# Splitting each accumulating scatter of expert rows into a left and a right half of 128 columns

## The chip, the cores and the metric

The kernel runs on one core of one Trainium2 chip. The metric is the device time of one execution in microseconds. Before the change three runs took 217.54 to 218.09 us, median 217.8 us.

## What is computed

A graph layer over 625 nodes of 256 features: a message-passing branch and an attention branch are added to x, then a mixture of 8 experts is added, of which each node uses the best two. Only the last stage is touched by the change:

```python
probs = softmax(xf @ gate_w + gate_b)
top2_vals, top2_idx = top_k(probs, 2)
cw = zeros((N, 8)).at[arange(N)[:, None], top2_idx].add(top2_vals)
for e in range(8):
    h = gelu(xf @ w1[e] + b1[e])
    y = h @ w2[e] + b2[e]
    out = out + cw[:, e, None] * y
```

## The kernel before

The first two thirds compute both branches and end with a float32 sum `acc` that SP stores into the output tensor in HBM (line 401, semaphore `acc_stored`). Normalized rows also go to `x2n_rows` in HBM.

Each of the 625 nodes has two chosen experts, so there are 1250 pairs. VectorE sorts them by expert into tiles of 128 slots; a tile holds slots of one expert alone and may be partly empty. There are at most XTILES = 17 tiles, at least XTILES_MIN = 10; how many there are is in the register `n_tiles` (14 with these inputs, by the count of scatters). `token_i` names the row that each slot reads; `dest_i` names the output row that it adds to, or a number out of bounds where the slot is empty.

The expert stage works through the tiles in order, on five queues at once:

- POOL gathers the rows of a tile from `x2n_rows` with an indirect DMA (line 489), four tiles ahead (AHEAD), and scatters finished rows to the output with another indirect DMA that adds to what is there (line 505). In program order: four gathers, the load of `n_tiles` (line 498), and then for each g a gather of tile g+4 if g+4 < 17, and the scatter of tile g. From g = 10 on the scatter stands in an `If` (line 518).
- SP passes each gather's arrival on as a count (lines 404 to 406), and at the very end waits until all scatters have landed (lines 410 to 414).
- TensorE turns a tile (line 1317), multiplies it by the first weights (1323), turns the hidden rows (1331) and multiplies them by the second weights (1338).
- ScalarE applies gelu (line 655).
- VectorE copies between PSUM and SBUF. In its loop it does, in this order: the copies for TensorE (lines 1032, 1027), the copy of a gathered tile x of g+3 (line 1047, waits for the gather of tile g+3), the bias of y of tile g (line 1038), and the weighted y of tile g into `y_all` (line 1040), which increments `y_copied`. `y_all` has room for all tiles, so VectorE never waits for a scatter.

A node's two pairs can lie in two different tiles, and the scatters add to the same output row. So the scatters must not overlap: each waits for the landing of the one before, `pool.wait_ge(y_scattered, 16 * g)` on line 504. A scatter also waits for its rows, `pool.wait_ge(y_copied, g + 2)` on line 502.

The name that the profile prints for `y_all` is A_space, for `x_all` qkT, for `x_rows` gT.

Of the kernel before, what the change touches and what calls it, by code (L numbers as in the profile page):

```python
# [23 lines left out]
ALU = mybir.AluOpType  # L24
# [4 lines left out]
N = 625  # L29
H, D = 8, 32  # L30
C = 256
# [104 lines left out]
def graph_layer(nc, x, esrc, edst, ew, cst, cols, rows, wqkvT, wprojT, gw1, gw2, gatew, fw1, fw2, fb2, out):  # L136
    with ExitStack() as ctx:
        def sb(name, shape, dt=F32):
            return ctx.enter_context(nc.sbuf_tensor(name, shape, dt))

        def sem(name):
            return ctx.enter_context(nc.semaphore(name))
# [142 lines left out]
        dest_i = sb("dest_i", [128, XTILES], I32)  # L285
# [7 lines left out]
        y_all = A_space[:, 0:XTILES * C]  # L293
# [19 lines left out]
        x2n_stored, acc_stored, y_scattered, all_scattered = (  # L313
            sem(n) for n in ("x2n_stored", "acc_stored", "y_scattered", "all_scattered"))
# [23 lines left out]
        mix_ps, mix_added = sem("mix_ps"), sem("mix_added")  # L338
        x2n_ready, x2T_ps, x2T_ready = sem("x2n_ready"), sem("x2T_ps"), sem("x2T_ready")
        gate_ps, logits_ready, exp_ready = sem("gate_ps"), sem("logits_ready"), sem("exp_ready")  # L340
        y_taken, fb2_in = sem("y_taken"), sem("fb2_in")
        sel_ready, rank_ps, place_ready, slots_ps, tokens_ready, dest_ready, meta_ready = (
            sem(n) for n in ("sel_ready", "rank_ps", "place_ready", "slots_ps", "tokens_ready", "dest_ready", "meta_ready"))
# [13 lines left out]
        @block.sync  # L357
        def _(sp):
            def rows_of_x(t0, t1, p0, p1):
                return x[t0 * R:t1 * R, :].rearrange("(t p) c -> p t c", p=R)[p0:p1]  # L360

            sp.dma_start(x_sb[0:EVEN, 0:1, :], rows_of_x(0, 1, 0, EVEN)).then_inc(x_even[0], 16)
            sp.dma_start(x_sb[EVEN:R, 0:1, :], rows_of_x(0, 1, EVEN, R)).then_inc(x_odd[0], 16)
            sp.dma_start(x_sb[0:EVEN, 1:3, :], rows_of_x(1, 3, 0, EVEN)).then_inc(x_even[1], 16)
            sp.dma_start(x_sb[EVEN:R, 1:5, :], rows_of_x(1, 5, EVEN, R)).then_inc(x_odd[1], 16)
            sp.dma_start(x_sb[0:EVEN, 3:5, :], rows_of_x(3, 5, 0, EVEN)).then_inc(x_even[2], 16)
            for k in range(KC):
                sp.dma_start(wqkv_sb[:, k, :], wqkvT[k * 128:(k + 1) * 128, :]).then_inc(wqkv_in[k], 16)
            sp.dma_start(rows_sb[:, ROW_BQKV:ROW_BQKV + 2 * C], rows[ROW_BQKV:ROW_BQKV + 2 * C].partition_broadcast(128)).then_inc(bias_in, 16)
            sp.dma_start(src_i[:, :], esrc[:, :]).then_inc(edges_in, 16)  # L370
            sp.dma_start(dst_i[:, :], edst[:, :]).then_inc(edges_in, 16)
            sp.dma_start(cst_sb[:, CST_IOTA:CST_DST], cst[:, CST_IOTA:CST_DST]).then_inc(keys_in, 16)
            sp.dma_start(w_sb[:, :], ew[:, :]).then_inc(weights_in, 16)
            sp.wait_ge(qkv_ps, 1)
            sp.dma_start(bv_col[:, :], rows[ROW_BQKV + 2 * C:ROW_BPROJ].rearrange("(m p) -> p m", p=128),
                         allow_slow_non_contiguous=True).then_inc(bv_in, 16)
            sp.dma_start(rows_sb[:, ROW_BPROJ:ROWS], rows[ROW_BPROJ:ROWS].partition_broadcast(128)).then_inc(rows_in, 16)
            sp.dma_start(cst_sb[:, CST_DST:CSTS], cst[:, CST_DST:CSTS]).then_inc(cst_in, 16)
            sp.dma_start(cols_sb[:, :], cols[:, :]).then_inc(cols_in, 16)
            for dst, src in ((wproj_sb, wprojT), (gw1_sb, gw1), (gw2_sb, gw2), (gatew_sb, gatew)):  # L380
                sp.dma_start(dst[:, :, :], src.rearrange("(k p) n -> p k n", p=128)).then_inc(wsmall_in, 16)

            def expert(e):
                sp.dma_start(arena[:, e * EXPERT:e * EXPERT + KC * HID].rearrange("p (k n) -> p k n", k=KC),
                             fw1[e].rearrange("(k p) n -> p k n", p=128)).then_inc(fw_in, 16)
                sp.dma_start(arena[:, e * EXPERT + KC * HID:(e + 1) * EXPERT].rearrange("p (k n) -> p k n", k=MC),
                             fw2[e].rearrange("(k p) n -> p k n", p=128)).then_inc(fw_in, 16)

            expert(0)
            expert(1)  # L390
            sp.wait_ge(adj_ready, 1)
            sp.wait_ge(pv_done, BURSTS)
            for e in range(2, NX):
                expert(e)


            for t in range(NT):
                sp.wait_ge(x2n_ready, t + 1)
                sp.dma_start(x2n_rows[t * R:(t + 1) * R, :], x2n[:, t, :]).then_inc(x2n_stored, 16)
            sp.wait_ge(mix_added, NT)  # L400
            sp.dma_start(out.rearrange("(t p) c -> p t c", p=R), acc[:, :, :]).then_inc(acc_stored, 16)
            sp.dma_start(fb2_sb[:, :], fb2.rearrange("e c -> (e c)").partition_broadcast(128)).then_inc(fb2_in, 16)

            for g in range(XTILES):
                sp.wait_ge(tile_in[g], 16)
                sp.sem_inc(tiles_here, 1)  # L406
            sp.sem_inc(tiles_here, 2)


            sp.wait_ge(meta_ready, 1)  # L410
            n_tiles = sp.value_load(meta_i[0:1, XTILES:XTILES + 1], min_val=XTILES_MIN, max_val=XTILES)
            sp.wait_ge(y_scattered, n_tiles * 16)
            sp.sem_inc(all_scattered, 1)
            sp.wait_ge(all_scattered, 1)


        @block.gpsimd
        def _(pool):
# [79 lines left out]
            n_tiles = pool.value_load(meta_i[0:1, XTILES:XTILES + 1], min_val=XTILES_MIN, max_val=XTILES)  # L498

            def scatter(g):  # L500

                pool.wait_ge(y_copied, g + 2)
                if g:
                    pool.wait_ge(y_scattered, 16 * g)
                nc.gpsimd.indirect_dma_start(  # L505
                    out=out[:, :], out_offset=bass.IndirectOffsetOnAxis(ap=dest_i[:, g:g + 1], axis=0),
                    in_=y_all[:, g * C:(g + 1) * C], in_offset=None, bounds_check=N - 1, oob_is_err=False,
                    compute_op=ALU.add).then_inc(y_scattered, 16)

            pool.wait_ge(acc_stored, 16)  # L510

            for g in range(XTILES):
                if g + AHEAD < XTILES:
                    gather(g + AHEAD)
                if g < XTILES_MIN:
                    scatter(g)
                else:
                    with pool.If(n_tiles > g):
                        scatter(g)
# [887 lines left out]
```

## Time and profile before

| what | value |
|---|---|
| median of three runs | 217.8 us |
| the profiled execution | 218.33 us |
| span of that execution, first to last instruction | 216.4 us |
| mean granted TensorE clock | 0.934 |
| busy: PE, DVE, ACT, POOL | 83%, 61%, 43%, 30% of the span |

The expert stage takes the last third, from about 136 us. Lines named in the views are those of the kernel. A row of POOL for an indirect DMA covers POOL's own work on it; the landing of its data is told apart, as a time from the start of that row. POOLq and SPq are the queues that hand instructions to the engines. PE is TensorE, DVE is VectorE, ACT is ScalarE.

### The profile page before, as it was taken

To read this page: it belongs to the slowest core of one execution; us is meant where nothing else is said; L and a number is where in the kernel's file an instruction comes from. 1 tells how busy PE (TensorE), PEld (TensorE's weight loads), DVE (VectorE), ACT (ScalarE), POOL (GpSimd) and SP (SyncE) were. 2 spreads that over 40 slices of the span, in tenths; PEclk is the share of its full clock that TensorE was granted. 3 is DMA by queue.
4 is the path that set the end of the run, shared out by engine and by line. 5 is a ranking of instruction groups with operands and counts; after the bars stand their busy time and mean duration, and the time that the engine had idled before them with its cause. 6 is when DMAs were issued, how large, how long until landed. Compare 5 with 4: busy or idle time off the path is not lost.

```text
span 216.4 us, 4231 instructions
## 1 busy us (share of the span) xinstructions
PE 179.8 (83%) x1340; PEld 113.8 (53%) x1341; DVE 132.4 (61%) x384; ACT 92.1 (43%) x190; POOL 65.1 (30%) x76
## 2 busy tenths in 40 slices
PE   3979969998996989999696549689999999998530
PEld 2555424664563655577475445336677676665320
DVE  2776779989999795515647848533454554444420
ACT  3335473756473666101230330205774775465200
POOL 0188888000000000000000000620456564555632
PEclk9999988999999999999999855859999999999995
DMA  5829600000000000399900137220311342232430
GB/s 131 270 68 361 223 0 0 3 0 5 3 0 3 3 2 3 104 321 374 355 12 2 47 114 259 64 73 0 48 34 32 50 62 40 59 48 41 57 51 6
DMA packets 14457, 18.00 MB, mean 83 GB/s; under 512 B 2454, under 2 KB 11211, under 8 KB 14315
## 3 DMA queue, kind: packets, MB, share of 16 engines
q1 hardware_dynamic: 11323, 14.22, 19.9%
q0 software_dynamic: 2832, 3.51, 9.3%
q8 instruction: 9, 0.15, 0.3%
q10 hardware_dynamic: 288, 0.07, 0.1%
q14 instruction: 5, 0.04, 0.1%
HBM read 15.24 MB, written 3.12 MB: 85 GB/s over the span
## 4 chain that ended last, share of the span: by engine, by line
PE 28%; DMA 28%; DVE 26%; issue 11%; ACT 4%; POOL 1%; SPq 1%; POOLq 0%; DVEq 0%
DMA out_dram<-A_space,dest_i 22%; PE ps L1158 7%; DVE arena L761 4%; PE ps L1227 4%; PE ps L1213 4%; PE ps L1141 4%; DVE arena L752 3%; PE ps L1323 3%; DVE arena L747 2%; DMA x2n_rows<-y 2%; PE ps L1122 2%; DMA x_sb<-x_dram 2%; DMA gT<-x2n_rows,token_i 2%; DVE ss L795 2%; ACT yT L561 1%
## 5 line engine op out<-in xcount | busy, mean ns | idle before, releaser
L573 ACT ACTIVATE arena<-ps,ones_c 125x626 f32<-125x626 f32 x40 | 29.3, 783 | 18.6 <-PE ps L1141 18.4
L505 POOL DMA_INDIRECT out_dram<-A_space,dest_i x14 | 22.2, 1587 | 32.9 <-DMA out_dram<-A_space,dest_i 22.9
L1338 PE MATMUL ps<-arena,hT_uT 128*128 x112 | 27.2, 385 | 4.0 <-DVE y_rows L1038 4.0
L655 ACT ACTIVATE hT_uT<-ps,cols_sb 128x128 f32<-128x128 f32 x56 | 16.0, 369 | 31.0 <-PE ps L1331 31.0
L1323 PE MATMUL ps<-arena,yT 128*128 x56 | 28.3, 631 | 0.7 <-DVE yT L1027 0.7
L489 POOL DMA_INDIRECT gT<-x2n_rows,token_i x1 | 1.3, 1297 | 87.2 <-DVE token_i L1002 87.2
L1338 PEld LDWEIGHTS ps<-arena,hT_uT 128*128 128x128 f32 x112 | 20.2, 190 | 7.6 <-issue 5.2
L761 DVE TENSOR_TENSOR arena<-arena,w 128x630 f16<-128x630 f16 (+1 forms) x48 | 21.4, 487 | 0.0
L650 ACT ACT_TABLE_LOAD x13 | 16.7, 1283 | 10.2 <-issue 9.5
L1141 PE MATMUL ps<-qkT 32*125 32x313 f32 x160 | 18.5, 481 | 2.0 <-ACT arena L573 2.0
L489 POOL DMA_INDIRECT qkT<-x2n_rows,token_i x16 | 15.7, 984 | 4.9 <-issue 4.9
L1158 PE MATMUL ps<-arena,v 125*32 125x314 f32 x160 | 15.1, 448 | 2.4 <-DVE yT L810 2.4
L1122 PEld LDWEIGHTS ps<-arena 128*128 128x128 f16 x324 | 13.6, 98 | 5.4 <-issue 4.9
L1032 DVE COPY hT_uT<-ps 128x512 f32<-128x512 f32 x14 | 9.7, 692 | 10.3 <-PE ps L1323 10.1
L1122 PE MATMUL ps<-arena 128*128 128x90 f16 x324 | 15.1, 204 | 0.9 <-DVE arena L761 0.9
L1158 PE MATMUL ps<-arena,ones_r 125*32 125x320 f32 x160 | 15.1, 448 | 0.0
L752 DVE TENSOR_TENSOR arena<-iota,srow 128x896 f16<-128x896 f16 (+1 forms) x24 | 14.7, 614 | 0.0
L1323 PEld LDWEIGHTS ps<-arena,yT 128*128 128x128 f32 x56 | 10.0, 200 | 8.6 <-issue 8.6
L1091 PE MATMUL ps<-wqkv_sb,xnT 128*125 128x512 f32 (+1 forms) x40 | 13.8, 488 | 0.2 <-ACT xnT L536 0.2
L1047 DVE COPY gT<-qkT 128x256 f32 (+1 forms) x15 | 4.7, 312 | 14.2 <-SPq L406 14.1
L747 DVE TENSOR_TENSOR arena<-iota,key 128x630 f16<-128x630 f16 (+1 forms) x24 | 12.2, 506 | 1.4 <-PE ps L1122 1.4
L1038 DVE TENSOR_TENSOR y_rows<-ps,qk_space 128x256 f32<-128x256 f32 x14 | 5.9, 424 | 11.2 <-issue 6.8
(198 smaller groups left out, 274.0 us busy)
## 6 DMA issues: line engine op xcount, KB each, us to landing
arena<-fw_dram SPq DMA_DIRECT2D x16, 512.0 KB, 8.0
qk_space<-fb_dram SPq DMA_DIRECT2D x1, 1024.0 KB, 11.8
wqkv_sb<-wqkvT_dram SPq DMA_DIRECT2D x2, 384.0 KB, 5.2
x2n_rows<-y SPq DMA_DIRECT2D x5, 125.0 KB
out_dram<-acc SPq DMA_DIRECT2D x1, 625.0 KB
gw_sb<-gw_dram SPq DMA_DIRECT2D x2, 256.0 KB, 5.2
x_sb<-x_dram SPq DMA_DIRECT2D x2, 224.0 KB, 4.1
cst_sb<-cst_dram SPq DMA_DIRECT2D x1, 433.0 KB, 5.7
```

The costliest lines, as they stand in the source:

```text
L489: nc.gpsimd.indirect_dma_start(out=x_all[:, g * C:(g + 1) * C] if g else x_rows[:, :], out_offset=None, in_=x2n_rows[:, :], in_offset=bass ...
L505: nc.gpsimd.indirect_dma_start(out=out[:, :], out_offset=bass.IndirectOffsetOnAxis(ap=dest_i[:, g:g + 1], axis=0), in_=y_all[:, g * C:(g + ...
L573: nc.scalar.activation(P[:, n % SLOTS, :, 0:HALF], ps[0:R, b:b + 2, 0:HALF], ACT.Square, bias=ones_c[0:R, 0:1]).then_inc(squares_ready, 1)
L650: nc.scalar.activation(warm[:, 0:1], eps_c[:, :], ACT.Gelu).then_inc(warmed, 1)
L747: nc.vector.tensor_tensor(pairs(oh_key[:, g, 0:count], KEYS), iota16[:, 0:KEYS].rearrange("p (k j) -> p k j", j=2).unsqueeze(1) .to_broadc ...
L752: nc.vector.tensor_tensor(pairs(oh_src[:, g, 0:count], 128), iota16[:, :].rearrange("p (k j) -> p k j", j=2).unsqueeze(1) .to_broadcast([1 ...
L761: last = nc.vector.tensor_tensor(pairs(oh_dst[:, g, part, 0:count], KEYS), pairs(oh_key[:, g, 0:count], KEYS), w2[:, part, tiles, :].unsqu ...
L1122: last = nc.tensor.matmul(ps[:, bank, at:at + KEYS], oh_src[:, g, q, :], oh_dst[:, g, part, q, :], start=(g == 0 and q == 0 and part == 0) ...
L1141: last = nc.tensor.matmul(ps[0:R, 2 * pair + i, 0:HALF], kT[j * D:(j + 1) * D, m, kt * R:(kt + 1) * R], qT[j * D:(j + 1) * D, m, a * HALF: ...
L1158: last = nc.tensor.matmul(ps[j * D:(j + 1) * D, bank, 0:width], left, P[:, (2 * b + j // 2) % SLOTS, j % 2, 0:width], start=(kt == 0), sto ...
L1323: last = nc.tensor.matmul(ps[:, 0, 0:HID], xT_t[:, k, :], arena[:, bass.ds(e * EXPERT + k * HID, HID)], start=(k == 0), stop=(k == KC - 1))
L1338: last = nc.tensor.matmul(ps[:, 3, 0:C], hT_t[:, m, :], arena[:, bass.ds(e * EXPERT + (KC * HID + m * C), C)], start=(m == 0), stop=(m == ...
```

## The change

Each scatter becomes two indirect DMAs in a row on POOL, with the same indices. The first adds columns 0 to 127 of the 128 rows, the second columns 128 to 255 (`element_offset` moves the destination by 128 elements). The first waits for and increments `y_scattered`, the second a new semaphore `right_scattered`. Halves of different sides never touch the same bytes. SP waits for both at the end.

```diff
@@ -338,6 +338,7 @@
+        right_scattered = sem("right_scattered")
@@ -411,7 +412,9 @@
             n_tiles = sp.value_load(meta_i[0:1, XTILES:XTILES + 1], min_val=XTILES_MIN, max_val=XTILES)
             sp.wait_ge(y_scattered, n_tiles * 16)
             sp.sem_inc(all_scattered, 1)
-            sp.wait_ge(all_scattered, 1)
+            sp.wait_ge(right_scattered, n_tiles * 16)
+            sp.sem_inc(all_scattered, 1)
+            sp.wait_ge(all_scattered, 2)
@@ -500,12 +503,14 @@
                 pool.wait_ge(y_copied, g + 2)
-                if g:
-                    pool.wait_ge(y_scattered, 16 * g)
-                nc.gpsimd.indirect_dma_start(
-                    out=out[:, :], out_offset=bass.IndirectOffsetOnAxis(ap=dest_i[:, g:g + 1], axis=0),
-                    in_=y_all[:, g * C:(g + 1) * C], in_offset=None, bounds_check=N - 1, oob_is_err=False,
-                    compute_op=ALU.add).then_inc(y_scattered, 16)
+                for half, landed in enumerate((y_scattered, right_scattered)):
+                    if g:
+                        pool.wait_ge(landed, 16 * g)
+                    nc.gpsimd.indirect_dma_start(
+                        out=out[:, :], out_offset=bass.IndirectOffsetOnAxis(ap=dest_i[:, g:g + 1], axis=0),
+                        element_offset=half * 128,
+                        in_=y_all[:, g * C + half * 128:g * C + (half + 1) * 128], in_offset=None, bounds_check=N - 1,
+                        oob_is_err=False, compute_op=ALU.add).then_inc(landed, 16)
```

## Rows read from the trace of the kernel before

**Rows 1.** The page: its heading, and the chain that ended last, by line.
```profile
span 216.4 us, 4231 instructions
DMA out_dram<-A_space,dest_i 22%; PE ps L1158 7%; DVE arena L761 4%; PE ps L1227 4%; PE ps L1213 4%; PE ps L1141 4%; DVE arena L752 3%; PE ps L1323 3%; DVE arena L747 2%; DMA x2n_rows<-y 2%; PE ps L1122 2%; DMA x_sb<-x_dram 2%; DMA gT<-x2n_rows,token_i 2%; DVE ss L795 2%; ACT yT L561 1%
```

**Rows 2.** The chain in order of time: start us, us, what; one period.
```profile
152.61 3.84 DMA out_dram<-A_space,dest_i
...
156.47 0.02 POOLq L504
...
157.33 3.72 DMA out_dram<-A_space,dest_i
```

**Rows 3.** POOL's timeline: start us, us, engine, line, operation, tiles [idle before].
```profile
152.61 1.64 POOL L505 DMA_INDIRECT out_dram<-A_space,dest_i  x1 [10.07 <-DVE A_space L1040]
154.55 1.00 POOL L489 DMA_INDIRECT qkT<-x2n_rows,token_i  x1 [0.31 <-issue]
...
186.25 0.99 POOL L489 DMA_INDIRECT qkT<-x2n_rows,token_i  x1 [0.30 <-issue]
...
190.78 0.99 POOL L489 DMA_INDIRECT qkT<-x2n_rows,token_i  x1 [0.30 <-issue]
193.64 1.59 POOL L505 DMA_INDIRECT out_dram<-A_space,dest_i  x1 [1.87 <-DMA out_dram<-A_space,dest_i]
...
200.18 0.98 POOL L489 DMA_INDIRECT qkT<-x2n_rows,token_i  x1 [0.31 <-issue]
...
207.40 1.59 POOL L505 DMA_INDIRECT out_dram<-A_space,dest_i  x1 [1.65 <-DMA out_dram<-A_space,dest_i]
211.72 1.57 POOL L505 DMA_INDIRECT out_dram<-A_space,dest_i  x1 [2.73 <-DMA out_dram<-A_space,dest_i]
```

**Rows 4.** Line 505 alone: durations in ns min/median/max, and landings.
```profile
L505 POOL DMA_INDIRECT out_dram<-A_space,dest_i x14: 1567/1586/1641, 152.6 to 211.7; - x14
...
DMA to landing us min/median/max: 3.1/3.7/3.9
```

**Rows 5.** Line 489 alone: the gathers.
```profile
L489 POOL DMA_INDIRECT qkT<-x2n_rows,token_i x16: 942/988/1048, 137.8 to 204.8; - x16
...
DMA to landing us min/median/max: 2.7/3.1/3.9
```

**Rows 6.** Line 498 alone, and the fourth gather in POOL's timeline.
```profile
L498 POOLq TENSOR_LOAD <-meta_i x1: 485/485/485, 136.2 to 136.2; - x1
...
140.35 0.95 POOL L489 DMA_INDIRECT qkT<-x2n_rows,token_i  x1 [0.30 <-issue]
```

**Rows 7.** The chain of waits ahead of the scatter of 207.40.
```profile
207.18 0.03 POOLq L518
```

**Rows 8.** VectorE's timeline: copies of x (1047) and of y (1040).
```profile
190.98 0.35 DVE L1040 TENSOR_SCALAR A_space<-y_rows,slot_w 128x256 f32 x1 [0.16 <-DVE y_rows L1038]
194.60 0.29 DVE L1047 COPY gT<-qkT 128x256 f32 x1 [2.19 <-SPq L406]
196.18 0.45 DVE L1040 TENSOR_SCALAR A_space<-y_rows,slot_w 128x256 f32 x1 [0.16 <-DVE y_rows L1038]
...
205.59 0.35 DVE L1040 TENSOR_SCALAR A_space<-y_rows,slot_w 128x256 f32 x1 [0.16 <-DVE y_rows L1038]
```

**Rows 9.** TensorE's timeline: the turn of h in two tiles.
```profile
150.45 0.60 PE L1331 MATMUL ps<-cst_sb,hT_uT 128*128 128x128 f32 x4
...
154.55 0.60 PE L1331 MATMUL ps<-cst_sb,hT_uT 128*128 128x128 f32 x4
```

**Rows 10.** Line 413 alone: SP's event after the last landing.
```profile
L413 SPq EVENT_SEMAPHORE  x1: 17/17/17, 214.8 to 214.8; - x1
```

**Rows 11.** Busy time by stretch; the last two columns: DMA share, GB/s.
```profile
193.60:195.20 1.60, 1.60 (x6) 0.58 (x4) 0.29 (x1) 1.53 (x5) 1.56 (x1) 1.00 0.03 10
...
195.80:197.10 1.30, 0.93 (x4) 0.86 (x5) 1.14 (x3) 0.50 (x2) 0.72 (x1) 1.00 0.66 70
...
214.00:214.50 0.50, 0.00 (x0) 0.00 (x0) 0.00 (x0) 0.00 (x0) 0.00 (x0) 0.50 0.41 44
```

## The prediction

> **What bounds the kernel now.** I read four views in this order. The page's heading and its chain by line [rows 1] come first: the transfer of expert rows from A_space to the output, issued on line 505, holds 22% of the chain that ended last, far more than any other single line. The chain of waits in order of time [rows 2] then shows the repeating unit. A scatter starts on POOL, lands 3.84 us later at 156.45, POOL's queue passes its wait on y_scattered, handles the instruction, and the next scatter starts at 157.33: 0.88 us from landing to start. This repeats 13 times for 14 scatters. From 152.61 on no compute engine stands in the chain: TensorE makes a tile of expert rows every 4.10 us as long as its inputs are there (the turn of h starts at 150.45 and 154.55 [rows 9]), while the scatters start at 152.61 and, 12 tiles later, at 207.40 [rows 3]: 54.79 / 12 = 4.57 us a tile. The thirteenth step, with no gather in it, takes 211.72 - 207.40 = 4.32 us.
>
> The second reading is POOL's own timetable. A scatter occupies POOL for 1.59 us (1567 to 1641 ns) out of the 3.7 us to landing [rows 4], the gather behind it for 0.99 us [rows 5], and there are 0.30 us ahead of a gather that waits for nothing: 154.55 is 0.30 after 152.61 + 1.64 [rows 3]. So one tile needs 1.59 + 0.30 + 0.99 + 0.30 = 3.18 us of POOL. Of the 4.57 us, 1.39 us are real room. The kernel is bound by one chain of landings, with POOL only 1.39 us behind it.
>
> **What the change takes away.** Only the wait of one half for the landing of the other. The left half of tile g+1 still waits for the left half of tile g. What can shorten that step is the smaller transfer. Its bound: the last scatter, started at 211.72, is seen as landed at 214.8 [rows 3, 10], 3.1 us, against 3.7 in the median. Its packets moved 0.5 us x 44 GB/s = 22 KB in the stretch where they are densest; those of the scatter started at 193.64 moved 1.3 us x 70 GB/s = 91 KB [rows 11]. So fewer rows and bytes are worth 0 to 0.6 us of a landing, and half of the bytes at an equal number of rows less than that; I take 0.1.
>
> **What it adds.** One more DMA_INDIRECT on POOL per tile. The trace has none with 512-byte rows, so its cost is bounded by two rows: from above by the present scatter, 1.59 us, which has the same 128 indices, the same bounds test and the same addition; from below by the gather, 0.99 us, which also names 128 rows of 1 KB but neither adds nor tests [rows 4, 5]. Below nothing it can't go: it is an instruction more. I take 1.59. A scatter's time hardly depends on how many of its rows are real: the last one, with few, has 1.57 at 211.72, the first 1.64 at 152.61 [rows 3]. So the time belongs to the list of 128 and to the kind of operation, and a half has both unchanged. Nor does VectorE disturb it: the copy of x on line 1047 at 194.60 lies inside the scatter of 193.64, which takes 1.59 like the others [rows 3, 8].
>
> The gap ahead of the second half has two bounds as well: 0.30 us, as ahead of a gather, or 0.88 us, as behind a landing. It depends on whether POOL's queue goes on to the next instruction while POOL still works. Two rows say it does. The load of n_tiles on line 498, which stands behind four gathers in program order, ran at 136.2, while the fourth of these gathers started at 140.35 [rows 6]. And the branch of line 518, behind the scatter, ran at 207.18, before that scatter started at 207.40 [rows 3, 7]. So the 0.88 us is paid only when the semaphore comes late. The right half's semaphore, 16 g of tile g-1, has been there for long (its successor starts 5.07 us after it, it lands 3.1 to 3.9 after its start, and the queue's share of the 0.88 fits between). I take 0.30.
>
> **The new period.** POOL per tile: left 1.59 + 0.30, right 1.59 + 0.30, gather 0.99 + 0.30 = 5.07 us. The left chain needs only 3.6 + 0.88 = 4.5 us, so landings no longer bind; POOL does. Twelve tiles: 12 x (5.07 - 4.57) = +6.0 us. Put differently, 1.89 us go into a room of 1.39.
>
> **The last step.** There is no gather between tiles 12 and 13, so POOL needs 3.78 us and the landing 3.44 + 0.88 = 4.32, as now: nothing, or -0.1 with the smaller half. Then the right half of tile 13 starts 1.89 us behind the left; its semaphore (right half of tile 12) allows exactly that. +1.9 us. SP's two extra instructions at the end are events of 17 ns like the one on line 413 [rows 10]; nothing is queued behind them: 0.
>
> **The loop through the gathers.** Behind POOL's new instruction is queued the gather of tile g+4, and for it waits the copy of x on line 1047, ahead of the copy of y (g+1) in VectorE's order. So a scatter of tile g+1 must also wait for that gather. Now it has room; then: gather at G, left half g at G + 1.29, left half g+1 at G + 6.36 by POOL. From the rows: the gather at 190.78 gives the copy of x at 194.60 and rows of y done at 196.18 + 0.45 = 196.63 [rows 3, 8], 5.85 us, and with 0.88 it is 6.73: 0.37 late. The one before gave 190.98 + 0.35 - 186.25 = 5.08 [rows 3, 8], with 0.88 it is 5.96: early enough. Only the last three gathers are of the slow kind (the last of them: 205.59 + 0.35 - 200.18 = 5.76 [rows 3, 8]), and since each gather stands ahead of the delayed half in the queue, the delays don't add up: +0.4 us. The expert's own pace of 4.10 us is hidden under 5.07; if POOL's time did not exist, it would be the floor.
>
> **Sum.** 6.0 + 1.9 + 0.4 - 0.1 = +8.2 us on a span of 216.4 [rows 1]. The profiled execution took 218.33, 0.5 above the median of 217.8; the sum goes to both alike: 226.5 for the profiled one, 226.0 for the median.
>
> **Rivals.**
>
> (a) A half costs POOL less, and the change gains. If generation goes with bytes or is as light as a gather's, 0.99 us, POOL needs 3 x 1.29 = 3.87 us per tile and no longer binds. The next floor is the gather loop: left half g-1, two gaps of 1.29 to the gather, then about 5.0 + 0.88 to left half g+1: 8.46 for two tiles, 4.23 each. That gives 12 x (4.23 - 4.57) = -4.1, +0.4 for the last gathers, -0.4 for the last step (landing without generation 3.7 - 1.59 = 2.1; 2.1 + 0.99 + 0.88 = 3.97 in place of 4.32), +1.3 for the last right half: -2.8, so 215.0. It decides from a half of about 1.28 us: there POOL's 4.45 saves 1.4 and the last right half costs 1.6. For it: the two kinds of instruction differ by 0.6 us, so something beyond the list of indices does cost. Against: they differ in kind at equal bytes, and the scatter with few real rows is no cheaper.
>
> (b) Generation is nearly free for POOL and a landing is all transfer and receipt. Then a left half would take 2.1 us, the chain 2.1 + 0.88 = 3.0, and TensorE's 4.10 us would be the pace [rows 9]: 12 x (4.10 - 4.57) = -5.6, -1.3 for the last step, +0.3 for the last right half: -6.6, so 211.2. For it: a POOL row might overlap the packets of its own DMA. Against: while the scatter of 193.64 holds POOL, the DMA engines are 0.03 busy; they are 0.66 busy from 195.80 on [rows 11]. The packets wait for the whole generation.
>
> The Trainium skill, "DMA: Bandwidth & Descriptors", section "Anatomy of one DMA — SWDGE (gpsimd) path", states this rule: descriptor generation is "small, variable", and most of a fixed 2 us is the write receipt. By that rule, the trace does not agree, since 1.59 of 3.7 us are POOL's.
>
> (c) The queue can't run ahead past a wait. Then both halves pay 0.88: 1.59 + 0.88 + 1.59 + 0.30 + 0.99 + 0.88 = 6.23, and 12 x 1.66 + 2.5 = +22.4: 240. For it: every scatter in the trace shows 0.88 us. Against: each of them really had a late semaphore, and [rows 6, 7].
>
> (d) Gathers land later behind two scatters. They show 2.7 to 3.9 us [rows 5]; with 3.9 for all, the loop gives 3.78 + 3.9 + 2.03 + 0.88 = 10.59 for two tiles, 5.30 each: 12 x 0.73 + 1.9 = +10.7, 228.5. The 2.03 is 196.63 - 194.60, from the copy of x to rows of y done.
>
> (e) VectorE's copy disturbs POOL's generation. Now that POOL would be the bound, a copy of 0.29 us under a half would lengthen each tile by as much: 13 x 0.29 = 3.8 more, 229.8. Against it is the undisturbed scatter of 193.64 [rows 3, 8]. The Trainium skill, "SBUF — State Buffer", section "SBUF: two separate sides", has this rule: a VectorE copy from SBUF to SBUF locks GpSimd out while it generates descriptors. By that rule, the trace does not agree.
>
> (f) The chains don't part: if both halves in fact waited for each other, a tile would hold two landings, 2 x 4.5 = 9.0 us: 13 x (9.0 - 4.57) + 4.5 = +62, 280. The diff gives each its semaphore, so this has next to no chance.
>
> **How the numbers follow.** Forecast 226.0 with 0.75; (a) 0.08; (b) 0.02; (c) and (f) together 0.05; (d) 0.08; (e) 0.02. Faster by over 0.3% comes from (b) and most of (a): 0.09; within 0.3% (about what a measurement of this kernel can tell from no change) from (a) near its point of 1.28 us: 0.01; slower 0.90. The range takes in the forecast with a half as short as 1.45 us (24 + 1 gaps of POOL, 25 x 0.14 = 3.5 less: 222.5) and, above, (d) and (e): 222.5 to 230.0. It leaves out (a), (b), (c) and (f).
>
> **What would show it.** In the profile after: 28 scatters on POOL of 1.55 to 1.64 us each (step one); a gap of 0.30 us ahead of the right half and ahead of the left half behind a gather (step two); left halves every 5.07 us; POOL busy from 152.6 to the end with no share of the chain left for landings except at the last step; the last right half 1.9 us behind the last left. TensorE should be idle about 1 us a tile. The prediction is wrong if a half shows near 1 us, or if gaps of 0.9 us stand ahead of halves whose semaphore had come.

## The result, and the profile after

| | before | after |
|---|---|---|
| median of four runs each | 217.94 us | 227.99 us |
| profiled execution | 218.33 us | 226.92 us |
| its span | 216.4 us | 224.8 us |
| first scatter starts, in that span | 152.61 | 151.94 |
| from there to the end of the span | 63.8 us | 72.9 us |

The change made the kernel slower: ratio 1.0423, 95% interval [1.0374, 1.0473]. Taken again in five more rounds it was 1.0383 [1.0329, 1.0436]. The last line of the table is the one to compare, because the time ahead of the first scatter differs from run to run in both kernels. From there on the loss is 9.1 us, and 9.1 / 217.9 is 4.2%.

From the page of the kernel after: the heading, the chain by line, and the group of the scatters (line 505 before, 509 now).

```profile
span 224.8 us, 4260 instructions
...
POOL out_dram L509 7%; PE ps L1163 7%; DMA out_dram<-A_space,dest_i 7%; DVE arena L766 4%; DMA qkT<-x2n_rows,token_i 4%; PE ps L1232 4%; PE ps L1218 4%; PE ps L1146 4%; DVE arena L757 3%; PE ps L1328 2%; PE ps L1343 2%; DVE arena L752 2%; DMA x2n_rows<-y 2%; PE ps L1127 2%; DMA x_sb<-x_dram 2%
...
L509 POOL DMA_INDIRECT out_dram<-A_space,dest_i x28 | 43.9, 1566 | 18.4 <-DVE A_space L1045 10.3
```

In [rows 1] the scatters' transfers held 22% of the chain. Now they hold 7%, and POOL's own work on line 509 has appeared with another 7%. So most of the chain has left the landings. The prediction had expected no share for them except at the last step, and the page still shows 7% for scatters and 4% for gathers. The scatters' share is mostly one of right halves, as here in the chain in order of time:

```profile
158.96 3.04 DMA out_dram<-A_space,dest_i
```

This right half lands at 162.00, just ahead of the left half that starts at 162.13, but in the code that left half waits for the landing of the left half before it. That one started at 157.07, and no half takes more than 3.3 us. So the view names what ended last beside it, and not what it waited for. The gathers' share is taken up under the gather loop below.

POOL's timeline after, which answers to [rows 3]: the first two tiles, two starts near the end, and the last two tiles.

```profile
151.94 1.64 POOL L509 DMA_INDIRECT out_dram<-A_space,dest_i  x1 [9.37 <-DVE A_space L1045]
153.88 1.56 POOL L509 DMA_INDIRECT out_dram<-A_space,dest_i  x1 [0.31 <-issue]
155.75 1.02 POOL L492 DMA_INDIRECT qkT<-x2n_rows,token_i  x1 [0.30 <-issue]
157.07 1.58 POOL L509 DMA_INDIRECT out_dram<-A_space,dest_i  x1 [0.30 <-issue]
158.96 1.55 POOL L509 DMA_INDIRECT out_dram<-A_space,dest_i  x1 [0.30 <-issue]
...
206.51 1.02 POOL L492 DMA_INDIRECT qkT<-x2n_rows,token_i  x1 [0.31 <-issue]
208.03 1.58 POOL L509 DMA_INDIRECT out_dram<-A_space,dest_i  x1 [0.50 <-DMA out_dram<-A_space,dest_i]
...
213.09 1.58 POOL L509 DMA_INDIRECT out_dram<-A_space,dest_i  x1 [0.30 <-issue]
214.97 1.55 POOL L509 DMA_INDIRECT out_dram<-A_space,dest_i  x1 [0.30 <-issue]
217.45 1.55 POOL L509 DMA_INDIRECT out_dram<-A_space,dest_i  x1 [0.93 <-DVE A_space L1045]
219.31 1.55 POOL L509 DMA_INDIRECT out_dram<-A_space,dest_i  x1 [0.30 <-issue]
```

Read the brackets: ahead of nearly every instruction POOL idles 0.30 us, whatever kind it is, and no more. Only three left halves behind the first idle longer: 0.34, 0.50 and 0.93 us. Otherwise POOL works without a pause that it could avoid. From the left half at 151.94 to the one at 213.09 are 12 tiles: 61.15 us, 5.10 each, against 4.57 before. The 0.50 ahead of 208.03 is one of two places where a left half came clearly late; the other is the last tile. The view puts the 0.50 down to a landing, but VectorE's row shows what it waited for:

```profile
206.89 0.35 DVE L1045 TENSOR_SCALAR A_space<-y_rows,slot_w 128x256 f32 x1 [0.16 <-DVE y_rows L1043]
...
216.31 0.35 DVE L1045 TENSOR_SCALAR A_space<-y_rows,slot_w 128x256 f32 x1 [0.16 <-DVE y_rows L1043]
```

Both left halves start 0.79 us behind the end of the copy of their rows (207.24 and 216.66).

Lines 509 and 492 alone in the kernel after, which answer to [rows 4, 5]: durations in ns (min/median/max), and times to landing.

```profile
L509 POOL DMA_INDIRECT out_dram<-A_space,dest_i x28: 1552/1557/1642, 151.9 to 219.3; - x28
...
DMA to landing us min/median/max: 2.9/3.2/3.3
```
```profile
L492 POOL DMA_INDIRECT qkT<-x2n_rows,token_i x16: 946/1020/1069, 137.8 to 211.8; - x16
...
DMA to landing us min/median/max: 2.7/3.1/3.7
```

A half takes POOL 1557 ns in the median where a whole scatter took 1586. It lands after 3.2 us where the whole one needed 3.7.

### The profile page after: what moved, and what is told of

It is laid out like the page before. It is cut to its first block, busy times and chain, and to the rows that moved or that the text cites. A ratio compares the mean times of both kernels' runs of the same rounds, so it can differ in the third digit from the quotient of the medians.

```text
span 224.8 us, 4260 instructions
## 1 busy us (share of the span) xinstructions
PE 181.5 (81%) x1340; PEld 113.6 (51%) x1341; DVE 132.3 (59%) x384; ACT 91.9 (41%) x190; POOL 87.2 (39%) x90
## 4 chain that ended last, share of the span: by engine, by line
PE 29%; DVE 26%; DMA 16%; issue 12%; POOL 9%; ACT 3%; DVEq 1%; POOLq 1%; SPq 1%
POOL out_dram L509 7%; PE ps L1163 7%; DMA out_dram<-A_space,dest_i 7%; DVE arena L766 4%; DMA qkT<-x2n_rows,token_i 4%; PE ps L1232 4%; PE ps L1218 4%; PE ps L1146 4%; DVE arena L757 3%; PE ps L1328 2%; PE ps L1343 2%; DVE arena L752 2%; DMA x2n_rows<-y 2%; PE ps L1127 2%; DMA x_sb<-x_dram 2%
## 5 line engine op out<-in xcount | busy, mean ns | idle before, releaser
L509 POOL DMA_INDIRECT out_dram<-A_space,dest_i x28 | 43.9, 1566 | 18.4 <-DVE A_space L1045 10.3
L1343 PE MATMUL ps<-arena,hT_uT 128*128 x112 | 29.1, 406 | 8.3 <-DVE y_rows L1043 8.3
L1343 PEld LDWEIGHTS ps<-arena,hT_uT 128*128 128x128 f32 x112 | 21.1, 198 | 13.2 <-issue 10.6
L492 POOL DMA_INDIRECT qkT<-x2n_rows,token_i x16 | 16.2, 1009 | 4.9 <-issue 3.7
```

The source lines that it names most:

```text
L492: nc.gpsimd.indirect_dma_start(out=x_all[:, g * C:(g + 1) * C] if g else x_rows[:, :], out_offset=None, in_=x2n_rows[:, :], in_offset=bass ...
L509: nc.gpsimd.indirect_dma_start(out=out[:, :], out_offset=bass.IndirectOffsetOnAxis(ap=dest_i[:, g:g + 1], axis=0), element_offset=half * 1 ...
L1343: last = nc.tensor.matmul(ps[:, 3, 0:C], hT_t[:, m, :], arena[:, bass.ds(e * EXPERT + (KC * HID + m * C), C)], start=(m == 0), stop=(m == ...
```

## The experiments

Times on the chip of these comparisons: the kernel before had a median of 219.07 us in the first four and 219.22 in the second four, which ran on the same chip. Every ratio is against those runs.

### Filling TensorE's idle time

```diff
                 down(g, expert_of(g))
+                keep_warm(4)
```

> The kernel after the change, with four idle 128x313 matmuls per tile behind the second expert product, so that TensorE's idle time (about 1 us a tile) is filled in part. Everything computed is unchanged. Theory A: the 2 us by which the measured median (228.0) lies above the sum (226.0) come from TensorE's granted clock, which in the profiled run had fallen to half by the last tile (its eight matmuls on the second weights took 3.60 us, 1.99 before) and in the longer runs fell earlier; then this kernel gives about 226.5, with the clock at 1.00 in every tile up to the last and little spread. Theory B: the spread has another cause; then the median stays at 227.5 to 228.5 with the same spread. Theory C: idle matmuls stand in the way of real ones: over 229.

Measured: 228.63 us, ratio 1.0413 [1.0363, 1.0462]. That is no faster than the split kernel without idle matmuls, so theory A's 226.5 did not come; it is 0.1 above theory B's range and below theory C's 229. TensorE in the profile after and in this one, last product of the last tile:

```profile
211.98 3.60 PE L1343 MATMUL ps<-arena,hT_uT 128*128 x8 [2.67 <-DVE y_rows L1043]
```
```profile
213.79 3.65 PE L1343 MATMUL ps<-arena,hT_uT 128*128 x8 [2.15 <-DVE y_rows L1043]
```

The granted clock in these 3.6 us is 0.53 in both, which is the lower level of 1.2 GHz for nearly all of the time; in the kernel before the same product takes 1.99 us at 1.00. TensorE had waited 2.67 and 2.15 us ahead of it, and 2.22 before. So the idle matmuls did not hold up the clock where theory A wanted it held, and the run does not tell what a higher clock would be worth. The slow product makes the last tile's rows late, and so the last left half waits for VectorE (0.93 ahead of 217.45), not for a landing. But that step takes 4.36 us, against 4.32 before, so it costs next to nothing more. The difference between executions lies elsewhere: here the first scatter starts at 153.58, in the profile after at 151.94. From there to the end are 73.1 and 72.9 us. The part that the change touches repeats within 0.3 us, with the slow last product in both. So the spread lies ahead of it, which is theory B's case; its cause stays open.

### Spare gathers on POOL

The kernel before, with n = 1 or 2 gathers more per tile (13 or 26 in all), each into one of four buffers in turn, with a semaphore of its own:

```diff
                 if g + AHEAD < XTILES:
                     gather(g + AHEAD)
+                    for i in range(n):
+                        spare(n * g + i)
```

> The kernel before, with one spare gather of 128 rows per tile behind the gather of each of the steps 0 to 12, into a buffer that nobody reads. Theory A (POOL's room: 4.57 us a tile, 3.18 in use): a spare gather takes 0.99 + 0.30 = 1.29 us of POOL and fits into 1.39: 217.9, no change within 0.5 us; scatters stay 4.57 us apart. Theory B (more indirect DMAs in flight slow the landings, which is what made the split kernel slower): landings of scatters grow above 3.7 us and the time is 2 us or more above the kernel before.

> The kernel before, with two spare gathers per tile instead of one. Theory A: POOL needs 3.18 + 2.58 = 5.76 us a tile, 1.19 more than the chain of landings: 12 x 1.19 = +14.3, so about 232, with 0.30 us gaps throughout on POOL. Theory B (landings): the rise from none to one spare and from one to two are alike. Theory C (a queue that doesn't run ahead past a wait): 0.58 us more a tile, 239.

Measured: one spare 220.04 us, ratio 1.0053 [1.0013, 1.0092]; two spares 235.28 us, ratio 1.0717 [1.0658, 1.0775]. POOL's timeline, one tile with one spare and one with two:

```profile
172.38 1.62 POOL L506 DMA_INDIRECT out_dram<-A_space,dest_i  x1 [0.55 <-issue]
174.31 1.07 POOL L490 DMA_INDIRECT qkT<-x2n_rows,token_i  x1 [0.31 <-issue]
175.68 0.95 POOL L516 DMA_INDIRECT xnT<-x2n_rows,token_i  x1 [0.30 <-issue]
177.09 1.61 POOL L506 DMA_INDIRECT out_dram<-A_space,dest_i  x1 [0.46 <-issue]
```
```profile
176.76 1.63 POOL L506 DMA_INDIRECT out_dram<-A_space,dest_i  x1 [0.30 <-issue]
178.69 0.99 POOL L490 DMA_INDIRECT qkT<-x2n_rows,token_i  x1 [0.30 <-issue]
179.98 0.95 POOL L516 DMA_INDIRECT xnT<-x2n_rows,token_i  x1 [0.30 <-issue]
181.24 0.95 POOL L516 DMA_INDIRECT xnT<-x2n_rows,token_i  x1 [0.30 <-issue]
182.49 1.61 POOL L506 DMA_INDIRECT out_dram<-A_space,dest_i  x1 [0.30 <-issue]
```

With one spare the scatter still idles 0.55 or 0.46: a little room is left, the tiles are 4.62 us apart (154.16 to 209.56), 0.05 more than before. With two there are 0.30 everywhere and 182.49 - 176.76 = 5.73 us a tile. That is theory A: 1.29 us fit into the room of 1.39, 2.58 do not. The first spare costs 1 us, the second some 15; theory B wanted them alike, and a queue that stops at a wait (theory C) would have shown 0.88. Landings of scatters, which theory B wanted longer, took 3.8 us in the median with one spare and 3.7 with two.

But theory A had promised no change for one spare, and there is one of 0.5%; with two it had promised 14.3 us, and there are 16.2. In the trace with one spare the stretch from the first scatter to the end is 65.5 us, 1.7 more than before: 0.6 in the twelve tiles, 0.3 in the last step, and 0.8 in POOL's drain at the end, to which a section below comes. With two spares the drain is 1.9 us longer than before, which is what theory A lacked.

### The left half alone

The right 128 columns of the expert sum are left out.

```diff
-                    in_=y_all[:, g * C:(g + 1) * C], in_offset=None, bounds_check=N - 1, oob_is_err=False,
+                    in_=y_all[:, g * C:g * C + 128], in_offset=None, bounds_check=N - 1, oob_is_err=False,
```

> The kernel before, with scatters of columns 0 to 127 alone: the right 128 columns of the expert sum are left out. It is the change without its second instruction. Theory A: generation stays at 1.56 us, the landing is 3.2 us as for the halves in the split kernel, plus 0.88 for the queue: 4.08 us a tile; TensorE's pace of 4.10 and the gather loop then bind: 12 x (4.15 - 4.57) = -5.0, last step -0.3, so 212.5. Theory B (a landing doesn't depend on bytes): 3.6 + 0.88 = 4.5 a tile, 216.5 to 217.5.

Measured: 212.55 us, ratio 0.9698 [0.9643, 0.9754]. Line 505 alone:

```profile
L505 POOL DMA_INDIRECT out_dram<-A_space,dest_i x14: 1567/1586/1641, 152.9 to 206.4; - x14
its engine sat idle before it (us, times) until:
  DVE A_space L1040: 18.6, 8
  DMA out_dram<-A_space,dest_i: 8.6, 6
...
DMA to landing us min/median/max: 2.9/3.2/3.3
```

This is the change without its second DMA per tile. That the time is theory A's to 0.05 us is in part luck: theory A counted 5.3 us off 217.8, and measured are 6.5 off 219.07. The trace has 57.9 us from the first scatter to the end, 5.9 less than before. Two things are read here. POOL's time for a scatter of 512-byte rows is 1586 ns, to the nanosecond that of 1 KB rows in [rows 4]: halving the bytes takes nothing off it. (That it would go by the number of indices is not shown, as every scatter here names 128.) And the landing is 3.2 us in place of 3.7, so a tile takes 4.13 us instead of 4.57. That is close to TensorE's own pace of 4.10: of the 13 scatters behind the first, seven now wait for their rows and six for a landing.

### The drain at the end

The time from the first scatter to the end grew by 9.1 us, and the steps between starts account for only 8.3 of it (67.4 us from the first start to the last, 59.1 before). SP saw the last landing at 222.3, but the span ends at 224.8, 2.5 us later; before, 214.8 and 216.4, 1.6 us. What ends last is POOL's own drain. In order: the row of the kernel before, the one after, two spares, and the experiment of this section (line 137 alone: count, duration in ns, start):

```profile
L137 POOLq DRAIN  x1: 4129/4129/4129, 212.0 to 212.0; - x1
```
```profile
L137 POOLq DRAIN  x1: 5429/5429/5429, 219.2 to 219.2; - x1
```
```profile
L137 POOLq DRAIN  x1: 6019/6019/6019, 227.4 to 227.4; - x1
```
```profile
L137 POOLq DRAIN  x1: 6199/6199/6199, 212.0 to 212.0; - x1
```

Before, the drain ends at 216.1, 2.8 us after the last generation is over (211.72 + 1.57 = 213.3). Set against the number of indirect DMAs in the program this gives 2.8 us for 31, 3.7 for 44 (one spare), 3.75 for 45 (the split), 4.7 for 57 (two spares). To tell a price per DMA from a wait for those still on their way, 28 gathers of rows of x were put into POOL's long idle time before the expert stage:

```diff
+            for i in range(28):
+                if i >= 4:
+                    pool.wait_ge(spare_in[i % 4], 16 * (i // 4))
+                nc.gpsimd.indirect_dma_start(
+                    out=spare_rows[:, i % 4, :], out_offset=None, in_=x[:, :],
+                    in_offset=bass.IndirectOffsetOnAxis(ap=src_i[:, 0:1], axis=0)).then_inc(spare_in[i % 4], 16)
             pool.wait_ge(tokens_ready, 1)
```

> The kernel before, with 28 spare indirect gathers of rows of x issued on POOL while it is idle between about 50 and 136 us (28 x 1.29 = 36 us), into a buffer that nobody reads. They are over long before the expert stage. Theory A (every indirect DMA of the program lengthens POOL's drain at the end by about 0.07 us: the time from POOL's last generation to the end of its drain was 2.83 us with 31 DMAs, 3.67 with 44, 3.75 with 45 and 4.73 with 57): with 59 DMAs the drain ends 4.8 us after the last generation and the kernel takes 2.0 us longer than before, 220 to 221 beside 218 to 219. Theory B (the drain waits only for DMAs that are still on their way, or for the last landing): 2.8 us and no change.

Measured: 220.37 us, ratio 1.0055 [1.0015, 1.0095]. In the trace the drain ends at 218.2, 4.9 us after the last generation (211.72 + 1.57 = 213.3), although the last scatter starts at 211.72 as before. The spare DMAs were over long before: POOL's first row of the expert stage tells that it had then been idle for 49.97 us, since 86.0.

```profile
136.01 0.94 POOL L497 DMA_INDIRECT gT<-x2n_rows,token_i  x1 [49.97 <-DVE token_i L1010]
```

So the drain's length follows the number of DMAs that POOL has issued in the whole program, (4.9 - 2.8) / 28 = 0.07 us each, and not what is on its way. Every DMA here names 128 rows, so a price per DMA and one per row are not told apart. The count from the last generation is rough, too: the left half alone has 2.6 us for 31 DMAs, and the two kernels of the next section have 2.7 for 28 and 3.8 for 42. Counted from the last landing, the times keep the order of the numbers of DMAs: 1.2 us for 28, 1.3 for 31 in both kernels that have 31, 1.8 for 42, 2.1 for 44, 2.35 for 45, 3.2 for 57, 3.3 for 59. From 31 to 59 that is 0.07 us each again. From which of the two the drain counts is not shown. The measured 1.2 us (0.3 to 2.1) is less than the 2.0 expected, which stands near the interval's end. The longer drain is shown by the trace, its full size in the time is not.

### The split with the gathers out of the way

12 gathers are issued ahead instead of 4, and those of tiles that don't exist are skipped, in POOL's loop and in SP's. (An uninitialized strip of `x_all` is set to zero in POOL's idle time.)

```diff
-AHEAD = 4
+AHEAD = 12
...
                 if g + AHEAD < XTILES:
-                    gather(g + AHEAD)
+                    with pool.If(n_tiles > g + AHEAD):
+                        gather(g + AHEAD)
```

> The split kernel with its gathers taken out of POOL's scatter loop: 12 gathers instead of 4 are issued ahead (AHEAD = 12), and those of tiles that don't exist (14 to 16 here) are skipped. The result is the full one. Theory A (POOL's occupation made the split slow, landings don't): two tiles still have a gather, 5.07 us each; then POOL needs 3.72 and the left chain 3.2 + 0.8 = 4.0 us, TensorE 4.10; 11 x 4.1 = 45.1. From the first left half to the last: 10.1 + 45.1 = 55.2 us (65.5 in the split kernel, 59.1 in the whole one), then 1.9 and a drain shorter by 3 x 0.07. That is about 1 % or 2 us under the kernel before, ratio 0.990. Theory B (two chains slow each other in the DMA engines): a left half every 4.5 us or more in spite of the free POOL, ratio 1.01 or above.

> The kernel before with the same change to its gathers (12 ahead, none for tiles that don't exist), whole scatters. Theory A (the chain of landings binds, gathers have no share in it): scatters stay 4.57 us apart and the time stays within 0.5 us of the kernel before; only the drain with 28 instead of 31 DMAs is shorter by 0.2. Theory B (gathers slow the landings of scatters or the supply of rows): 2 us or more faster.

Measured: with split scatters 217.54 us, ratio 0.9915 [0.9881, 0.9949]; with whole scatters 218.92 us, ratio 0.9996 [0.9960, 1.0032]. Both are theory A's times; the whole scatters stay 4.55 us apart. POOL's timeline of the split one, from the last gather of its first tiles on:

```profile
156.81 1.02 POOL L498 DMA_INDIRECT qkT<-x2n_rows,token_i  x1 [0.30 <-issue]
158.13 1.58 POOL L515 DMA_INDIRECT out_dram<-A_space,dest_i  x1 [0.30 <-issue]
160.01 1.55 POOL L515 DMA_INDIRECT out_dram<-A_space,dest_i  x1 [0.30 <-issue]
162.10 1.55 POOL L515 DMA_INDIRECT out_dram<-A_space,dest_i  x1 [0.54 <-issue]
163.96 1.55 POOL L515 DMA_INDIRECT out_dram<-A_space,dest_i  x1 [0.30 <-issue]
166.09 1.55 POOL L515 DMA_INDIRECT out_dram<-A_space,dest_i  x1 [0.58 <-issue]
...
206.74 1.55 POOL L515 DMA_INDIRECT out_dram<-A_space,dest_i  x1 [0.55 <-issue]
```

From 158.13 on no gather stands between the halves. Left halves are 162.10 - 158.13 = 3.97 and 3.99 us apart, and POOL has idle time of its own again (0.54, 0.58). From the first scatter to the last start of a left half are 206.74 - 152.99 = 53.75 us, against 65.5 in the split kernel and 59.1 before. (Theory A had 55.2, with a gather between two pairs of halves; there is one such pair.) Two chains side by side don't slow each other: a half lands after 3.2 us here, as the left half alone did. What they needed was POOL's time. (Gathers that are 12 tiles ahead also take away the gather loop; that POOL's time was the bound is told by the gaps of 0.30 in the split kernel.) The same gathers moved under whole scatters bring nothing, because there POOL had room anyway and the landing set the pace.

What binds the split one now is its own chain of left landings, and not TensorE, as the last left half shows by VectorE's copy of its rows and by the waits on line 514 for the landings:

```profile
204.14 0.35 DVE L1052 TENSOR_SCALAR A_space<-y_rows,slot_w 128x256 f32 x1 [0.17 <-DVE y_rows L1050]
L514 POOLq EVENT_SEMAPHORE  x13: 17/17/17, 156.4 to 205.9; - x13
```

Its rows are there at 204.49, the landing before it comes at 205.9, and it starts at 206.74, 0.83 us behind the landing. A tile takes 3.2 + 0.83 us, 4.06 measured over the last 11 steps, just under TensorE's 4.10.

The gathers ahead have a price of their own: the first scatter stands behind 13 of them. With whole scatters the last gather in its way ends at 154.86 and the scatter starts at 155.16, although its rows were there at 153.30; by the 0.88 us of the kernel before it would have started at 154.2 (an estimate). With split ones the same estimate gives 0.6 us (152.99 for 152.4). So the stretch from the first scatter to the end is 2.6 us shorter with split scatters (61.2 for 63.8), and the kernel only 1.9 by the ratio (1.1 to 2.6).

### The split once more

> The kernel after the change, unchanged, for a narrower interval and a second profile. Theory: from the first scatter's start to the end of the span the profile before has 63.8 us and the profile after 72.9, +9.1; what comes ahead of the first scatter varies by up to 2 us from run to run with where TensorE's granted clock is halved, in both kernels alike. So the ratio is 1 + 9.1/218 = 1.042, this profile again has 72.9 us (0.3 either way) from the first scatter to the end, and POOL's last drain ends 3.75 us after its last descriptor generation. Rival: if the 0.9 us by which the end grew is chance, the stretch comes out near 72.0.

Measured: 227.75 us, ratio 1.0383 [1.0329, 1.0436], from the first scatter to the end 226.7 - 153.65 = 73.05 us. The drain ends 3.75 us after the last generation. The stretch repeats, so the 0.9 us of the end is no chance.

## Why the prediction was right, and where it was not

The forecast was 226.0 us, +8.2, in a range of 222.5 to 230.0; measured were 227.99, and 9.1 us of loss in the stretch that the change touches. Sign and mechanism held. Step by step:

- **The bound.** One chain of landings with 1.39 us of room on POOL: shown by the spare gathers. One nearly fits, two don't.
- **POOL's price for a half,** 1.59 us with a gap of 0.30: measured 1.557 and 0.30. This excludes rival (a), 215.0, and rival (b), 211.2. The left half alone shows that half the bytes take nothing off it.
- **The new period.** 5.07 us, and 12 tiles +6.0 us: POOL's own is 5.06, with the gather slightly dearer (1.02) and the half slightly cheaper. All 12 steps together took 61.15 us, +6.4, and the forecast had 6.4 with the gather loop. That these agree to 0.1 is in part luck, as the next item shows.
- **The gather loop,** +0.4: there, but smaller. The gather of 201.44 gives rows of y at 207.24, 5.80 us later, and the left half starts 0.79 behind them, not 0.88: 208.03, where POOL alone would have had it at 207.83. One more left half (167.23) was late by 0.04. The other 0.2 us over 12 x 5.06 are a first half of 1.64 us and some gathers of up to 1.07. The loop runs close behind POOL all the way, with rows ready 0.8 to 1.9 us ahead of each left half, and so the chain of the page passes through landings of gathers.
- **The landing of a half.** The prediction took 0.1 us off; it was 0.5 (3.2 for 3.7). This term was mis-sized, without effect in this kernel since POOL bound, and decisive in the one with the gathers moved.
- **The last step.** 4.36 us in place of the forecast 4.2, and for another reason: not the landing but the last tile's rows, made late by products at a granted clock of 0.53.
- **The end.** Here a step failed. The prediction gave 0 to what follows the last landing, naming only SP's two instructions. In its place the runs show POOL's drain, 0.9 us longer for 14 DMAs more. Of this 0.8 reached the end. With it the sum is 6.4 + 0.04 + 1.86 + 0.8 = 9.1, the measured stretch.

Rival (c), a queue that stops at its waits, is excluded by the 0.30 ahead of right halves whose semaphore had come. Rival (d), gathers that land later, did not come: 2.7 to 3.7 us, median 3.1. Rival (f) is excluded by the same halves. On rival (e): halves took 1552 to 1642 ns, and most of them had one of VectorE's copies beside them; the copy of x at 199.96, 0.29 us long, lies inside the half of 199.58, which took 1.55. Nothing of 0.29 us a tile shows. The Trainium skill, "SBUF — State Buffer", section "SBUF: two separate sides", has the rule that such a copy locks GpSimd out of generation; this trace does not agree.

POOL's own work was 1.55 to 1.64 us of the 3.2 to landing, and it set the pace. The Trainium skill, "DMA: Bandwidth & Descriptors", section "Anatomy of one DMA — SWDGE (gpsimd) path", calls descriptor generation "small, variable"; by this trace it is half of the time to landing, and nearly constant.

The median lies 2 us above the forecast; 0.9 us of it is in the stretch after the first scatter. The rest stands ahead of it, where the change has no part: the first scatter started at 151.94 in one profile of the split kernel and at 153.65 in the other, while before it was 152.61. What sets this in a run was not tried.

## What to carry to other kernels

Before a chain of indirect DMAs is split into parallel chains, add up what the issuing engine spends per step with its fixed gaps, and compare the increase with the room under the chain: here 1.89 us went into 1.39. Splitting by columns halves the bytes but not POOL's time for a DMA, so here it paid only once other DMAs had been moved off the engine's loop, and only down to the next bound (the left chain's own landing and queue, 4.06 us a tile, with TensorE's 4.10 right beside it). Moving the gathers without splitting gained nothing, and splitting without moving them cost 4%; both together gained 0.8% (0.5 to 1.2).

## What was not expected of the hardware

POOL's drain at the end of the program grows with the number of indirect DMAs issued anywhere in it: 2.8 us after the last generation with 31 of them, 3.75 with 45, 4.9 with 59, though 28 of those were issued more than 120 us before. At 0.07 us each it made 0.8 of the 9.1 us, and it was the one term that the prediction had left out. It also explains why a spare gather that fits into the room is not free: 13 of them lengthened the drain by 0.8 us; the kernel grew by 1.2 (0.3 to 2.0).

The time to landing of an accumulating scatter fell from 3.7 to 3.2 us when its rows were halved from 1 KB to 512 bytes, with the same 128 indices and the same 1.59 us of POOL (left half alone).
